# Masked copies that read a PSUM bank, and two products of the mix on VectorE, in the last stage of a graph network

### Which function is being tuned?

```python
h = jnp.maximum(_layernorm(x, axis=-1), 0.0)
all_msgs = jnp.einsum('nh,thd->ntd', h, message_W) + message_b   # t: 8 types
msg = all_msgs[src, edge_type]
messages = jax.ops.segment_sum(msg, dst, num_segments=num_nodes)
gi = messages @ gru_w_ih.T + gru_b_ih
gh = h @ gru_w_hh.T + gru_b_hh
r = jax.nn.sigmoid(i_r + h_r)
z = jax.nn.sigmoid(i_z + h_z)
n = jnp.tanh(i_n + r * h_n)
x = x + (1.0 - z) * n + z * h
```

### Which lines change?

The masked copies read the relu from the bank P_S, where ScalarE now writes it in place, and no longer from H; the own rows' relu goes to H as before. TensorE's next transposes into that bank wait until the eight masked copies have read it. The difference h-n and the product z*(h-n) are computed by VectorE, at two places of its loop, and no longer by GpSimd.

```diff
@@ -905,16 +905,18 @@
                                    scale=s.RS[c.slot(4) // 2][:, b, j:j + 1])
             i.then_inc(s.norm, 1)
 
-        def edge_transposes(pe, s, c, banks):
+        def edge_transposes(pe, s, c, banks, masked=None):
             b = c.slot(2)
             pe.wait_ge(s.norm, c.n + 1)
             if c.has_before(1):
                 pe.wait_ge(s.relu, c.n)
+                if masked:
+                    pe.wait_ge(masked, ETYPES * c.n)
             for j in range(2 * TILES):
                 i = pe.transpose(banks[j // TILES][:, j % TILES * ROWS:(j % TILES + 1) * ROWS], s.HN[b][:, j, :], ident[0:ROWS, 0:ROWS])
             i.then_inc(s.tr, 1)
 
-        def edge_relu(act, s, c, banks, used):
+        def edge_relu(act, s, c, banks, used, src_stays=False):
 
             act.wait_ge(s.tr, c.n + 1)
             depth = len(s.H)
@@ -922,7 +924,8 @@
                 for u in used:
                     act.wait_ge(u, c.n + 1 - depth)
             for k in range(2):
-                i = act.activation(s.H[c.slot(len(s.H))][:, k, :], banks[k][:, 0:CHUNK], ACT.Relu)
+                H = banks[k][:, 0:CHUNK] if src_stays and k == 0 else s.H[c.slot(len(s.H))][:, k, :]
+                i = act.activation(H, banks[k][:, 0:CHUNK], ACT.Relu)
             i.then_inc(s.relu, 1)
 
         def wait_scatters(pool, s):
@@ -1191,16 +1194,7 @@
 
                 @block.gpsimd
                 def _(pool):
-                    def h_minus_n(c):
-                        b = c.slot(2)
-                        pool.wait_ge(nn, c.n + 1)
-                        pool.tensor_tensor(D[b][:, :], s.H[c.slot(len(s.H))][:, 1, :], NN[b][:, :], ALU.subtract).then_inc(diff, 1)
-                        pool.wait_ge(diff, c.n + 1)
-                        if c.has_before(2):
-                            pool.wait_ge(summed, c.n - 1)
-                        pool.tensor_tensor(D2[b][:, :], Z[b][:, :], D[b][:, :], ALU.mult).then_inc(zdiff, 1)
-
-                    skewed(EDGE_CHUNKS, [(8, h_minus_n), (11, lambda c: scatter(pool, s, c, out)),
+                    skewed(EDGE_CHUNKS, [(11, lambda c: scatter(pool, s, c, out)),
                                                   (0, lambda c: gather(pool, s, c, x1_table)),
                                                   (2, lambda c: edge_rstd(pool, s, c))])
                     wait_scatters(pool, s)
@@ -1241,7 +1235,7 @@
                             i = pe.transpose(P_O[0:ROWS, j * F:(j + 1) * F], D3[c.slot(2)][:, j * ROWS:(j + 1) * ROWS], ident[:, :])
                         i.then_inc(tro, 1)
 
-                    skewed(EDGE_CHUNKS, [(10, tr_out), (7, gate_mm), (6, messages), (4, lambda c: edge_transposes(pe, s, c, (P_S, P_D)))])
+                    skewed(EDGE_CHUNKS, [(10, tr_out), (7, gate_mm), (6, messages), (4, lambda c: edge_transposes(pe, s, c, (P_S, P_D), masked))])
 
                 @block.scalar
                 def _(act):
@@ -1263,7 +1257,7 @@
                         act.activation(NN[b][:, :], NT2[b][:, :], ACT.Tanh, bias=bih[:, 2:3]).then_inc(nn, 1)
 
                     skewed(EDGE_CHUNKS, [(4, lambda c: edge_norm(act, s, c)), (7, sigmoids), (7, tanh),
-                                                 (4, lambda c: edge_relu(act, s, c, (P_S, P_D), (diff, msg)))])
+                                                 (4, lambda c: edge_relu(act, s, c, (P_S, P_D), (diff,), src_stays=True))])
 
                 @block.vector
                 def _(dve):
@@ -1278,7 +1272,7 @@
                         for t in range(ETYPES):
                             if c.has_before(2):
                                 dve.wait_ge(msg_used, ETYPES * (c.n - 2) + t + 1)
-                            dve.scalar_tensor_tensor(HM[ETYPES * b + t][:, :], TYPE[k][:, :], float(t), s.H[c.slot(len(s.H))][:, 0, :],
+                            dve.scalar_tensor_tensor(HM[ETYPES * b + t][:, :], TYPE[k][:, :], float(t), P_S[:, 0:CHUNK],
                                                      ALU.is_equal, ALU.mult).then_inc(masked, 1)
 
                     def total(c):
@@ -1302,6 +1296,18 @@
                         if c.has_before(2):
                             dve.wait_ge(nn, c.n - 1)
                         dve.tensor_tensor(NT2[b][:, :], P_NI[:, 0:CHUNK], NT[:, :], ALU.add).then_inc(nt2, 1)
+
+                    def h_minus_n(c):
+                        b = c.slot(2)
+                        dve.wait_ge(nn, c.n + 1)
+                        dve.tensor_tensor(D[b][:, :], s.H[c.slot(len(s.H))][:, 1, :], NN[b][:, :], ALU.subtract).then_inc(diff, 1)
+
+                    def keep_share(c):
+                        b = c.slot(2)
+                        dve.wait_ge(diff, c.n + 1)
+                        if c.has_before(2):
+                            dve.wait_ge(summed, c.n - 1)
+                        dve.tensor_tensor(D2[b][:, :], Z[b][:, :], D[b][:, :], ALU.mult).then_inc(zdiff, 1)
 
                     def mix(c):
                         b = c.slot(2)
@@ -1320,7 +1326,7 @@
                                           X1[b][:, :, :], ALU.add).then_inc(s.x_out, 1)
 
                     skewed(EDGE_CHUNKS, [(4, lambda c: edge_shift(dve, s, c)),
-                                                 (2, lambda c: edge_stats(dve, s, c, TILES)),
+                                                 (8, h_minus_n), (2, lambda c: edge_stats(dve, s, c, TILES)), (8, keep_share),
                                                  (10, add_rows),
                                                  (5, mask),
                                                  (2, lambda c: edge_variance(dve, s, c)), (7, candidate), (9, mix), (6, total)])
```

### What does the profiler show before the change?

One profiled execution on the slowest core, in us unless ns is written; L12 is line 12 of the kernel. 1 busy time (PEld: TensorE's weight loads), 2 busy tenths in 40 slices (PEclk: granted clock), 3 DMA queues, 4 the chain that ended last, 5 costly groups with the idle time before them and its releaser, 6 DMA issues. The chain is left out here.

```text
span 2957.1 us, 37707 instructions
## 1 busy us (share of the span) xinstructions
PE 2334.2 (79%) x8967; PEld 1296.3 (44%) x8967; DVE 2340.0 (79%) x4955; ACT 1801.5 (61%) x4260; POOL 2296.6 (78%) x1369
## 2 busy tenths in 40 slices
PE   3999999999999999758777777548877778777785
PEld 2555555555555555434443444224333333333342
DVE  4899999999999999869999999737455544555563
ACT  1888888888888888657777777423233322233231
POOL 3888888888888888425665666678888888888897
PEclk9999999999999999978889888669888888887887
DMA  3565555555555555344444444233333223333341
GB/s 82 162 187 173 169 178 183 171 176 174 181 176 176 177 176 176 116 115 111 118 122 122 123 123 117 64 101 92 83 90 91 81 82 83 95 92 85 83 100 35
DMA packets 381643, 372.59 MB, mean 126 GB/s; under 512 B 77622, under 2 KB 291644, under 8 KB 381424
## 3 DMA queue, kind: packets, MB, share of 16 engines
q1 hardware_dynamic: 301424, 309.90, 35.8%
q0 software_dynamic: 80000, 60.28, 8.5%
HBM read 206.59 MB, written 167.26 MB: 126 GB/s over the span
## 5 line engine op out<-in xcount | busy, mean ns | idle before, releaser
L780 PE MATMUL bank<-nH1T,whh_T 128*128 128x512 f32 x1176 | 537.7, 593 | 3.6 <-ACT nZ L729 3.5
L569 POOL TENSOR_TENSOR nRS<-nVE,minus_half 128x8 f32<-128x8 f32 x199 | 415.5, 2088 | 54.5 <-DVE nVE L615 48.8
L848 POOL DMA_INDIRECT mXS<-x_table,src_idx x200 | 342.2, 1711 | 80.1 <-issue 65.8
L870 POOL DMA_INDIRECT out<-mOUT,end_idx x200 | 334.6, 1673 | 55.8 <-issue 55.8
L579 POOL DMA_INDIRECT nPICK<-in_x,src_idx x200 | 305.2, 1526 | 70.3 <-issue 69.3
L870 POOL DMA_INDIRECT x_table<-gOUT,end_idx x200 | 294.1, 1471 | 69.2 <-issue 58.9
L1215 PE MATMUL bank<-mHM,msgW_sb 128*128 128x500 f32 x800 | 345.3, 585 | 0.0
L579 POOL DMA_INDIRECT nPICK<-in_x,dst_idx x200 | 305.4, 1527 | 50.5 <-issue 48.8
L694 ACT ACTIVATE nHN<-nX,nNB,nRS 128x128 f32<-128x128 f32 x784 | 320.4, 479 | 7.9 <-DVE nNB L626 7.9
L67 DVE BATCH_NORM_STATS2 nST<-nX 128x6 f32<-128x256 f32 x784 | 297.7, 422 | 9.5 <-DMA nX<-in_x 2.8
L904 ACT ACTIVATE mHN<-mXS,mNB,mRS 125x128 f32<-125x128 f32 x200 | 82.2, 484 | 349.4 <-DVE mNB L896 349.4
(11 more groups left out here) (183 smaller groups left out, 5523.7 us busy)
## 6 DMA issues: line engine op xcount, KB each, us to landing
nX<-in_x SPq DMA_DIRECT2D x196, 256.0 KB
x_table<-nX SPq DMA_DIRECT2D x196, 256.0 KB, 3.4
out<-nOUT SPq DMA_DIRECT2D x196, 256.0 KB
gKC<-e_keep_cut SPq DMA_DIRECT2D x50, 500.0 KB, 6.4
mKC<-e_keep_cut SPq DMA_DIRECT2D x50, 500.0 KB, 6.6
x_src<-nPICK SPq DMA_DIRECT2D x50, 250.0 KB
x_dst<-nPICK SPq DMA_DIRECT2D x50, 250.0 KB
gXS<-x_src SPq DMA_DIRECT2D x50, 250.0 KB
```

The source lines that it names most:

```text
L569: pool.tensor_tensor(RS[b][:, :, :], VE[b][:, :, :], minus_half[:, 0:2 * TILES].rearrange("p (k j) -> p k j", k=2), ALU.pow).then_inc(rstd, 1)
L780: i = pe.matmul(P[:, :], whh_T[:, g, :], H1T[c.slot(6)][:, :], start=True, stop=True)
L848: pool.indirect_dma_start(out=s.XS[b][:, j, :], out_offset=None, in_=table, in_offset=bass.IndirectOffsetOnAxis(ap=src_idx[:, t:t + 1], ax ...
L870: pool.indirect_dma_start(out=to, out_offset=bass.IndirectOffsetOnAxis(ap=end_idx[:, t:t + 1], axis=0), in_=s.OUT[b][:, j, :], in_offset=None,
```

### How long did it take before?

| what | value |
|---|---|
| median of three runs | 2960.24 us |
| profiled execution, its own time | 2958.8 us |
| its span | 2957.1 us |
| busy: PE, DVE, ACT, POOL | 79%, 79%, 61%, 78% |
| 2500 to 2600 us: busy PE, DVE, ACT, POOL | 73.31, 51.42, 28.44, 88.40 us |
| 2500 to 2600 us: granted TensorE clock | 0.84 |
| first and last scatter of the message stage | 2045.6, 2952.2 us |
| the sum of the mix on DVE (two SBUF tiles), at 2601.73 and 2613.44 | 0.67 us each |
| POOL's issues at 2601.79 and 2613.68 (over those sums) | 1.67, 1.56 us |
| POOL's issue at 2612.10 (over the candidate's steps on DVE, each with an operand in PSUM) | 1.28 us |

### What was predicted before the run?

GpSimd (POOL) was taken to bound the kernel: issues 24.6, root 2.94 and stalls 2.4 us make 30.0 us per two chunks, 15.0 per chunk, raised to 15.5; 41 x 5.0 = 205 us off 2960 gives 2755 us, range 2705 to 2825.

### Faster or slower?

The kernel now needs 7.9% less time.

The changed kernel takes 2725.15 us (median of 4 runs, 2724.87 to 2725.95) against 2959.07 us for the kernel before on the same chip: a ratio of 0.9208, 95% interval 0.9192 to 0.9224, or 234 us less. The profiled execution has a span of 2723.6 us. The forecast was 2755 us, with a range of 2705 to 2825.

What follows compares the result with a forecast made beforehand.

Steps and rivals of the forecast that it cites:

- a pattern that repeats every 40.96 us per two chunks without a gap: GpSimd's timeline before the change: scatter to scatter, no gap but 0.3 us before each indirect transfer, so GpSimd sets the pace.
- the step with the largest term of the sum: Issue overlapping VectorE's eight masked copies: takes 5.05 us instead of 1.24, about 3.8 us of standstill; reading PSUM removes it.
- six stalls of 0.4 us: GpSimd's issues per two chunks: VectorE's moved products and sums of two SBUF tiles lengthen them, 6 x 0.4 = 2.4 us.
- The period: GpSimd's two chunks after the change: 24.6 us of issues, 2.94 of root, 2.4 of stalls, 30.0 us in all.
- the 41 steady chunks of the forecast: Message stage: some 41 of 50 chunks run in the steady pace, each saving 5.0 us, 205 us in all.
- the allowance on top: Time per chunk raised from 15.0 to 15.5 us because three engines lie within 10% of each other.
- estimates of 15, 14 and 13 to 14 us: Time per chunk after the change: GpSimd 15.0 us, TensorE 14 us, VectorE 13 or 14 us.
- The new wait of the transposes: TensorE's transposes wait for the masks: off the path, as masks are done before the messages of the chunk ahead end.
- The rival of the forecast: GpSimd stalls in masks whatever their source, root delayed: a pair takes about 42 us, kernel 2985 us; chance of slower 0.04.

### Why was the prediction right?

**POOL set the pace before.** The forecast read this from a pattern that repeats every 40.96 us per two chunks without a gap. It held. With the two products of the mix moved from POOL to DVE alone, the period fell to 36.45 us and the time from 2958.81 us (the kernel before, measured along with it) to 2866.37 us, although DVE had more to do.

**The masked copies stalled POOL because they read two tiles of SBUF.** This is the main cause of the gain, and it was the step with the largest term of the sum: 3.8 us per chunk. With the copies reading PSUM alone, and the products left on POOL, the kernel took 2791.57 us, 167 of the 234 us. The issues under the copies, one of 5.04 and one of 4.93 us in every two chunks before, took 1.36 us or less, the period from 40.96 to 32.76 us, while the copies themselves took the same 4.75 us. With the products moved alone, one issue under each chunk's copies still took 5.12 or 5.17 us. The Trainium skill states the rule in "SBUF — State Buffer", section "Who interferes with whom": a DVE instruction with two SBUF inputs contends with a GpSimd instruction that reads SBUF, and one with at most one SBUF input, outside the two-port modes, does not. If an indirect issue counts as an instruction that reads SBUF (its indices lie in the SBUF tiles `src_idx` and `end_idx`), that rule holds it up under copies from SBUF and not under copies from PSUM, and the runs agree in both directions. The same section reports a probe in which `tensor_tensor` did not stall a DMA; here a single `tensor_tensor` of 0.67 us lengthens an indirect issue by up to 0.45 us, and for these issues the measurement decides. That the issues' reads of SBUF are what is held up was not tried by itself.

**The two parts don't quite add up.** Alone they save 167 and 92 us, 260 together; both at once save 234. In periods: 8.2 and 4.5 us, and 11.2 together. Moving the products frees 4.96 us of POOL per two chunks, but puts four more operations with two SBUF inputs on DVE. How much of that comes back depends on which of DVE's operations are running when an issue starts. With the copies still reading SBUF, the sixteen issues grew by only 0.5 us (28.20 to 28.69 us), because the two sums of the mix, which had cost 0.8 us before, no longer met the start of an issue; with the copies reading PSUM, they grew by 2.0 us (20.01 to 22.01). The 1.5 us between these are what the two parts lack (8.2 + 4.5 less 11.2). In the changed kernel six issues per two chunks take 1.5 to 1.7 us instead of 1.2 to 1.3, about 2.2 us in all (the 16 issues take 22.01 us; at the usual 1.20 us of a scatter and 1.28 us of a gather they would take 19.8). The forecast had six stalls of 0.4 us, 2.4 us. That its number of stalls came out is in part luck: it took every such operation to cost a stall, while with the copies alone, and two sums of the mix per period, there was none, and with one copy and one product less per chunk there were three of six.

**The period was forecast at 30.0 us and is 29.77.** 16 issues take 22.01 us and the gaps ahead of them 4.8, the root takes 2.94. With the 41 steady chunks of the forecast, 41 x (20.48 - 14.88) = 230 us: 2729, against 2725 measured.

**The one step that was mis-sized is the allowance on top.** The forecast raised 15.0 to 15.5 us per chunk because three engines, with estimates of 15, 14 and 13 to 14 us, came within 10% of each other, and so arrived at 2755. Nothing was lost that way: a chunk takes 14.88 us. The allowance, 41 x 0.5 = 20 us, is two thirds of the difference of 30 us; another 41 x 0.12 = 5 us is the period, 15.0 against 14.88. Its ground was also weaker than it looked: PE needs 13.49 us per chunk, but DVE only 11.8, a fifth less than POOL. PE was near but not in the way: with one scatter of four left out, which takes work from POOL alone, the kernel took 2671.46 us, and a chunk 13.49 us, which is PE's pace.

**The new wait of the transposes costs nothing, but not for the reason given.** The forecast said that the masked copies are done before the messages of the chunk ahead end. Once per two chunks they are not: the copies end at 2324.02 us, the message passes at 2322.76, and PE waits 1.40 us. It has that much time to spare as long as POOL needs 14.88 us per chunk and PE 13.49; and with one scatter of four left out, and the wait still in place, PE was busy all the time. The rival of the forecast, that this wait and the bank held by the copies would delay the root and make the kernel slower, didn't come true.

**PE's clock was a consequence.** In the hundred microseconds from 2300 on, PE's granted clock is 0.81 before and 0.98 after, between its two levels of 1.2 and 2.4 GHz and now nearly all at the upper one. Before, PE idled up to 7.7 us ahead of a set of transposes, and after 5.81 us of idling the set took 1.93 us instead of 1.07 us. This could look like the source of the gain. But with one message product and one copy less per chunk, which takes 0.84 us from PE at full clock and nothing from POOL, POOL still worked without a gap, and the period fell by 1.0 us for two chunks only as far as POOL's own issues became shorter, not by the 1.7 us taken from PE. And where POOL was given less to do, with one scatter of four left out, the time fell with POOL's work, by 54 us.

### What carries over to other kernels?

When GpSimd issues indirect transfers all the time, look for issues much longer than the rest and for what VectorE does in those moments: here eight operations with two SBUF inputs cost 3.8 us per chunk, and reading one input from PSUM took the whole of it away at no cost to VectorE. Add up the limiting engine over one repeat of its pattern, and take the forecast from that sum; an allowance for engines that come near should be backed by a dependency or left out. Moving elementwise work from GpSimd to VectorE can pay less than its time on GpSimd if both inputs lie in SBUF: here up to 2.0 of 4.96 us came back as longer issues, when an operation was running at the moment an issue started.

### What did the runs show that had not been expected?

- It is the start of an issue that counts. In the steady parts of the six traces, from 2060 us on, an issue that starts while the difference, the product or the sum runs on VectorE ends 1.05 to 1.17 us after that operation does (359 cases). Where such an operation begins 0.2 us or more after the start of an issue, that issue takes 1.19 to 1.30 us, its usual time (202 cases). So how much such an operation costs POOL depends on how the two lists happen to line up.
- A short operation of VectorE with one SBUF input, the one-hot of the types (24 x 500, int32 to bf16), takes 0.46 us in the steady part of the kernel before and with the copies from PSUM alone, but mostly 0.78 to 0.84 us in every kernel that has the two products on VectorE, whatever the copies read. In the changed kernel's first chunks, while no scatters are issued yet, it takes 0.45 to 0.46 us. The long ones, 144 in the steady parts, began 0.80 to 1.06 us after the start of an issue, and each ended 0.20 to 0.25 us after that issue did; the short ones that began during an issue did so 0.20 to 0.36 us after its start. That looks as if the late part of an issue holds this operation up, but no run tried it. As VectorE isn't the limit, it costs nothing here.
- POOL's arithmetic delays VectorE too: the tiny shift of the norm takes 1.21 us when it starts during POOL's difference of the mix, and 0.17 us or less in the changed kernel.
- Back-to-back operations let no issue through: in the kernel before, an issue that started 0.85 us after the first of eight masked copies had begun ended only 1.1 us after the last, whereas a single sum of 0.67 us lengthens an issue by 0.3 to 0.45 us.
